# A graph-attention layer with a mixer: edge batches spaced and built differently in the attention loop

### What does this kernel compute?

```python
# GAT: 4 heads of 128 columns, softmax over the edges of a target, then batch norm over nodes
alpha = leaky_relu(a_src[src] + a_dst[dst] + a_edge, 0.2)
amax  = segment_max(alpha, dst)
ex    = exp(alpha - amax[dst])
out   = segment_sum(h[src] * (ex / segment_sum(ex, dst)[dst]), dst) + bias
gat   = (out - out.mean(0)) / sqrt(out.var(0) + 1e-5) * gamma + beta
# mixer: 8 heads of 64 columns over all 1250 nodes
attn  = softmax((relu(q) @ relu(k).T) / (k_sum + 1e-6));  mix = (attn @ v) @ Wo.T + bo
x = x + gat + mix
x = x + ffn(layernorm(x))          # routed experts, shared convolutions, final layer norm
```

### What was edited?

First and last batch tick move from 28 and 222 to 33 and 210 (3.47 ticks a batch where it was 3.80), and every tick counted from `LAST_PUT` moves 12 earlier: division from 239 to 227, node sums from 240 to 228, centring from 252 to 240, the end of the loop from 276 to 264. The membership is compared on VectorE for one head (128 columns instead of 512) and ScalarE copies it to four heads. Two small VectorE operations on the pairs become one, and VectorE's order within a tick changes.

```diff
-        FIRST_TICK, LAST_TICK = 28, 222
+        FIRST_TICK, LAST_TICK = 33, 210
+        AT_HEADS = 2
...
+            near = [sb(f"near{b}", [P, NB, WD]) for b in range(2)]
-            a_dst_c = sb("a_dst_c", [P, NC])
+            both = sb("a_dst_and_shifts", [P, 2, NC + 1])
+            a_dst_c = both[:, 0, 1:NC + 1]
-            shifts = sb("shifts", [P, NC + 1])
+            shifts = both[:, 1, :]
...
                     def spread_logits(g):
-                        step(dve.tensor_tensor(mine[b].rearrange("p c h d -> p c (h d)"),
-                                               number_hd[:].rearrange("p h d -> p (h d)").unsqueeze(1).broadcast_to([P, NB, P]),
-                                               rec_all[:, chunks, 0:1].broadcast_to([P, NB, P]), ALU.is_equal))
-                        step(dve.tensor_scalar(other[:], mine[b][:, :, 0, :], 1.0, -LOW, ALU.subtract, ALU.mult))
+                        if g >= 2:
+                            dve.wait_ge(s_copied, g - 1)
+                        dve.tensor_tensor(near[b][:], number_hd[:, 0:1, :].broadcast_to([P, NB, WD]),
+                                          rec_all[:, chunks, 0:1].broadcast_to([P, NB, WD]), ALU.is_equal).then_inc(s_near, 1)
+                        dve.wait_ge(s_near, g + 1)
+                        step(dve.tensor_scalar(other[:], near[b][:], 1.0, -LOW, ALU.subtract, ALU.mult))
...
                     def join_max(g):
-                        for j, v in enumerate((a_dst_c[:, chunks], shifts[:, after])):
-                            ins = dve.tensor_tensor(pairs[b][:, :, j, :], v.unsqueeze(2).broadcast_to([P, NB, GH]),
-                                                    quarter[:].unsqueeze(1).broadcast_to([P, NB, GH]), ALU.mult)
-                        ins.then_inc(s_pair, 1)
+                        dve.tensor_tensor(pairs[b][:], both[:, :, after].rearrange("p j c -> p c j").unsqueeze(3).broadcast_to([P, NB, 2, GH]),
+                                          quarter[:].unsqueeze(1).unsqueeze(1).broadcast_to([P, NB, 2, GH]), ALU.mult).then_inc(s_pair, 1)
...
                     def show_weights(g):
+                        dve.wait_ge(s_copied, g + 1)
...
                     for tick in range(TICKS):                     # VectorE
-                        for g in batches(tick, AT_EXPO):
-                            exponents(g)
+                        for g in batches(tick, AT_ADD):
+                            accumulate(g)
+                        for g in batches(tick, AT_JOIN):
+                            join_max(g)
                         if h + 1 < MH and 1 <= u <= NM:
                             maximum(h + 1, u - 1)
                         if 2 <= h + 2 < MH and u in (10, 14):
                             low_part(h + 2, u // 14)
-                        for g in batches(tick, AT_ADD):
-                            accumulate(g)
+                        for g in batches(tick, AT_EXPO):
+                            exponents(g)
                         for g in batches(tick, AT_SHOW):
                             show_weights(g)
-                        for g in batches(tick, AT_JOIN):
-                            join_max(g)
...
+                    def copy_to_heads(g):                         # ScalarE, at tick +2
+                        act.wait_ge(s_near, g + 1)
+                        if g >= 2:
+                            act.wait_ge(s_shown, g - 1)
+                            act.wait_ge(s_mine, g - 1)
+                        act.copy(mine[g % 2], near[g % 2][:].unsqueeze(2).broadcast_to([P, NB, GH, WD])).then_inc(s_copied, 1)
...
                     def turn_mine(g):                             # TensorE
+                        pe.wait_ge(s_copied, g + 1)
```

More of the change, by code:

```diff
@@ L605, in layer @@
             s_got = [sem(f"features_{b}_gathered") for b in range(NF)]
+            s_near = sem("membership_ready")
+            s_copied = sem("membership_copied_to_heads")
             s_wide = sem("wide_logits_ready")
@@ L977, in _ @@
                             dve.wait_ge(s_ct, 1)
-                            dve.tensor_copy(a_dst_c[:], mine_ps[:, 0:NC]).then_inc(s_ctc, 1)
+                            dve.tensor_copy(a_dst_c, mine_ps[:, 0:NC]).then_inc(s_ctc, 1)
                             dve.tensor_copy(reset[:], mine_ps[:, NC:2 * NC]).then_inc(s_ctc, 1)
@@ L1125, in _ @@
                             weights(g)
+                        for g in batches(tick, AT_HEADS):
+                            copy_to_heads(g)
                         if 0 <= tick - AT_DIVIDE < NT:
```

### What does the profiler show before the change?

One profiled execution on the slowest core, in us unless ns is written; L12 is line 12 of the kernel. 1 busy time (PEld: TensorE's weight loads), 2 busy tenths in 40 slices (PEclk: granted clock), 3 DMA queues, 4 the chain that ended last, 5 costly groups with the idle time before them and its releaser, 6 DMA issues. The chain is left out here.

```text
span 1449.1 us, 18393 instructions
## 1 busy us (share of the span) xinstructions
PE 1231.8 (85%) x6426; PEld 777.0 (54%) x6426; DVE 798.5 (55%) x1922; ACT 356.1 (25%) x757; POOL 496.2 (34%) x522
## 2 busy tenths in 40 slices
PE   2937898896999999999999999575999999999960
PEld 1513343343565565656556566222788778766640
DVE  6995456343676878678776876158400231133325
ACT  0100211132324333333423233331211020133330
POOL 2006777776234343433334341201300007411132
PEclk9967999798789999889989989796999999999985
DMA  9401322425356565656645565503111038289858
GB/s 356 167 30 37 92 75 68 102 42 159 99 150 164 138 170 147 162 144 166 160 115 131 153 122 94 187 19 88 31 44 44 23 23 284 40 272 321 290 157 190
DMA packets 128868, 190.36 MB, mean 131 GB/s; under 512 B 41948, under 2 KB 85644, under 8 KB 124760
## 3 DMA queue, kind: packets, MB, share of 16 engines
q1 hardware_dynamic: 98584, 115.24, 27.2%
q0 software_dynamic: 30192, 73.95, 20.3%
HBM read 148.13 MB, written 48.58 MB: 136 GB/s over the span
## 5 line engine op out<-in xcount | busy, mean ns | idle before, releaser
L1194 PE MATMUL summed<-prob,v_now 128*128 128x512 f32 (+1 forms) x480 | 244.2, 594 | 0.1
L760 POOL DMA_INDIRECT rec_table<-rec,row_i x167 | 167.9, 1006 | 160.4 <-issue 160.4
L1050 ACT ACTIVATE prob<-logits_mn 128x512 f32<-128x512 f32 (+1 forms) x240 | 125.1, 526 | 210.6 <-PE logits_mn L1182 209.0
L1181 PE MATMUL logits_mn<-q_twice,k_both 128*128 128x512 f32 (+1 forms) x240 | 176.4, 735 | 0.4 <-ACT prob L1050 0.4
L773 POOL DMA_INDIRECT xn_t<-feature_table,row_i x104 | 104.0, 1000 | 170.8 <-PE acc_ps L1228 146.2
L773 POOL DMA_INDIRECT feat_c<-feature_table,row_i x104 | 102.1, 982 | 157.2 <-PE acc_ps L1228 132.8
L825 DVE TENSOR_REDUCE part_max<-logits_nm 128x1 f32<-128x512 f32 x150 | 102.8, 685 | 66.6 <-PE logits_nm L1157 66.4
L1610 PE MATMUL up<-yn_t_hi,w_hi 128*128 128x512 f32 (+1 forms) x360 | 129.1, 359 | 0.0
L1610 PE MATMUL up<-yn_t_lo,w_hi 128*128 128x512 f32 (+1 forms) x360 | 128.3, 356 | 0.0
L1610 PE MATMUL up<-yn_t_hi,w_lo 128*128 128x512 f32 (+1 forms) x360 | 128.0, 356 | 0.0
L1157 PE MATMUL logits_nm<-k_both,q_twice 64*128 64x512 f32 (+1 forms) x226 | 98.2, 462 | 24.7 <-DVE part_max L825 21.3
(11 more groups left out here) (346 smaller groups left out, 2063.4 us busy)
## 6 DMA issues: line engine op xcount, KB each, us to landing
w_x<-in_experts SPq DMA_DIRECT2D x21, 1025.0 KB, 8.0
acc_table<-rec SPq DMA_DIRECT2D x208, 64.5 KB, 3.1
w_keep<-in_experts SPq DMA_DIRECT2D x8, 1025.0 KB, 7.0
tok<-token_table SPq DMA_DIRECT2D x29, 256.0 KB, 7.6
q_two<-q_table SPq DMA_DIRECT2D x16, 320.0 KB, 6.8
token_table<-in_x SPq DMA_DIRECT2D x2, 2500.0 KB, 18.4
k_two<-k_table SPq DMA_DIRECT2D x16, 312.5 KB, 6.2
x<-in_x SPq DMA_DIRECT2D x6, 768.0 KB, 6.5
```

The source lines that it names most:

```text
L760: pool.indirect_dma_start(rec_table, bass.IndirectOffsetOnAxis(ap=row_i[:, c:c + 1], axis=0), rec[:, c, :], None, bounds_check=P * NC - 1, ...
L1050: act.activation(prob[0:rows(m), k % 3, 0:n], logits_mn[k % 2][0:rows(m), 0:n], ACT.Exp).then_inc(s_pr, 1)
L1181: pe.matmul(logits_mn[k % 2][0:rows(m), 0:n], k_both[b][:, cols], q_twice[b][:, at:at + n], start=True, stop=False)
L1194: pe.matmul(summed[:, 0:n], v_now[h % NS][0:rows(m), m, :], prob[0:rows(m), k % 3, 0:n], start=(m == 0), stop=(m == NT - 1)).then_inc(s_pv, 1)
```

### How long did it take before?

| what | value |
|---|---|
| time, median of three runs | 1442.22 us (1440.45 to 1445.54) |
| the profiled execution's own time | 1450.81 us |
| its span | 1449.1 us |
| PE busy | 1231.8 us, 85% of the span |
| DVE busy | 798.5 us, 55% |
| POOL busy | 496.2 us, 34% |
| ACT busy | 356.1 us, 25% |

### What was expected?

TensorE was taken to set the pace in the tick loop. Gains of 9 us at the start, 11 us at the end and 2 us from fewer cold restarts gave 1442.2 - 22 = 1420 us, range 1408 to 1434 us.

### Did it help?

The edit saved 3.1% of the run time.

The changed kernel takes 1396.67 us (median of four runs, 1392.85 to 1404.45) against 1443.88 us for the kernel before on the same chip: a ratio of 0.9688, 95% interval 0.9626 to 0.975, or about 47 us less. The forecast was 1420 us. The profiled execution took 1399.87 us, its span is 1398.1 us.

The account below looks back on a forecast made before the run.

Parts of the forecast that it names:

- The start: TensorE's wait before the first transposed batch: five more units ahead of it fill 9.2 us of 12.3 us.
- The end: TensorE's two waits before the node sums, 17.3 us: last-head units fill part, some 6 us remain, 11 us gained.
- The middle: TensorE's twenty short waits for VectorE's row maxima, 15.7 us: taken as unchanged, plus or minus 8 us.
- The clock: TensorE's clock: fewer cold restarts, an estimated 2 us gained.
- The rival: Row maximum behind accumulation and join, exponential behind membership: TensorE waits 31 us more, about 1451 us; chance of slower 0.07.

### Why was the prediction too high: VectorE's order was missed?

The change made the kernel 47 us faster (1443.88 to 1396.67 us); 22 us were forecast. **The main cause is the new order of VectorE's work within a tick; the new ticks add to the gain only together with it.** With the old order put back the changed kernel took 1474.65 us. The new ticks alone made the kernel before slower on the same chip, 1488.27 instead of 1451.48 us. The new order alone made it faster, 1423.0 instead of 1445.99 us, and order and ticks together gave 1402.45 us even with the old, heavier batch.

The forecast was a sum of four terms: 9 us at the start of the batches, 11 us at their end, nothing in the middle, and 2 us from TensorE's clock. Of the 51 us by which the profiled span fell, 14.9 us are less idling of TensorE and 36.1 us are the same matmuls done in less busy time. So it was the clock term that failed.

*The start (9 us forecast): close.* Five more units were to fill 9.2 of a 12.3 us wait before the first transposed batch. The wait is gone but for 4.0 us, which TensorE now spends waiting for a row maximum that VectorE holds behind the first gathered features: 8.3 us. The 12.3 us themselves are those of one execution: with the new order alone, in the old ticks, the wait was 4.2 us, after a stretch (280 to 350 us) with TensorE's clock at 0.79 instead of 0.87.

*The end (11 us forecast): right in kind, too large.* The node sums did move into the last head and still wait there for the batch norm's constants. 11.2 us of 17.3 us remained, so 6 us were gained. A unit was priced at up to 1.84 us, and those of the last head take 1.32 us, so that they cover less; the constants also came 27.1 us after the last accumulation instead of 23.7.

*The middle (no change forecast, plus or minus 8 us): right in length, by luck.* TensorE's short waits for row maxima were to stay at 15.7 us, and they are 15.5 us. But they did not stay as they were; two effects cancelled. A batch every 3 or 4 ticks puts its join and the spreading of the next batch on one tick whenever the spacing is 3: by the tick formula 10 of 51 spacings before, 27 of 51 now. With the old order this raised the waits from 15.7 to 45.3 us. With the new order they were 15.5 us in the same ticks. What the order removes is a queue on VectorE: with the old order put back, 15.8 us of the waits stood behind a join and a spreading in one piece; in the changed kernel the row maximum goes between the two, and none do. The Trainium skill (PSUM — Partial Sum Buffer, section Engine vs sequencer instructions) says that VectorE's queue is strictly first in, first out. The traces agree: at one place in the run with the old order put back, the row maximum started at 376.01 us, 3.7 us after its scores were done, behind a join (from 372.85 us) and a spreading (from 374.61 us), and TensorE stood still for 2.92 us.

*The clock (2 us forecast, "from fewer cold restarts of TensorE"): the step that failed.* No row stood behind the 2 us, and VectorE's order, which moved the clock, had no term in the sum. TensorE executed the same 6426 matmuls in 36.1 us less busy time. Over the stretch with batches its granted clock rose from 0.91 to 0.96, which is 49.7 us against 19.7 us of (1 - granted clock) x length. With the old order put back it was 0.87 in the new ticks; with the new order alone, in the old ticks, it was 0.94. In the kernel before, a wait of 1.84 us at 421 us was followed by some 17 us at the lower level (1.2 of 2.4 GHz) with TensorE fully busy. The Trainium skill (TensorE: Matmul & The Clock Gate, section A second HAM failure mode: psum-queue depth-cycling) tells of a kernel whose TensorE idled briefly and often, so that its clock swung between the two levels. The rows at 421 us agree as far as one fall behind a short wait goes.

*The rival held part of the gain itself.* The forecast's way to a slower kernel was that accumulation and join stand ahead of the row maximum, for 31 us more of waits. The join does stand directly in front of 10 of the changed kernel's 12 late maxima between 372 and 846 us, but for 9.2 us in all. The same order keeps the join apart from the spreading, and the kernel got faster.

What stays open: by what way the order lifts the clock, and how much time one wait costs through it. At about 14.5 us of waits for row maxima in the stretch, the clock was 0.91 in the kernel before, 0.94 with the new order alone, and 0.97 with order and ticks new and the old batch, so the total of these waits does not settle it. Holding up ten maxima in the changed kernel by 3.4 us each gave 1419.59 to 1475.13 us, too wide to say. And the order was moved as a whole: that parting join and spreading is what counts is read from the traces and was not tried by itself. The lighter batch shows no difference beyond the intervals: 1402.45 against 1396.67 us with new order and ticks, 1423.0 against 1419.73 us with the new order and old ticks, 1488.27 against 1474.65 us with the old order and new ticks.

### What carries over to other kernels?

When engines walk through one schedule in step, look at what stands ahead of the operation that the bounding engine needs next, above all two steps that fall on the same tick; putting the awaited operation between them can be worth more than making them cheaper. A denser schedule is not neutral: check which steps fall on the same tick before and after. And price a wait of the matmul engine by its granted clock over the whole stretch, not by its length alone.

### What did the runs show of the hardware?

In the kernel before, TensorE's granted clock fell to 0.50 behind a wait of 1.84 us at 421 us, in a stretch in which it was 96% busy (531.36 of 552.60 us), and stayed there for some 17 us of unbroken work. Not each wait does it: in the changed kernel waits of 1.05 us at 463 and 714 us left the clock at 1.00, and with order and ticks new and the old batch so did one of 1.52 us at 473 us.
